# Moving the state update of a chunk behind its output projection

## The diff under test

The update of the state rows and the building of the diagonals for the next chunk become a function `state_rows`. The prefix stages call it where it stood. The main stages call it at the end of the chunk, after the `Wo` matmuls and the copy of their result. No operation is added or removed.

```diff
-            for r in range(NKC):
-                pS, w2 = rot2.next()
-                mm(pS[:, :], s_diag[:, r, :], s_S[:, r, :], start=True, stop=False,
-                   wait=w2 + ([(ve, dgv)] if r == 0 else []))
-                mm(pS[:, :], s_kgT[:, c, r, :],
-                   s_v[:, c, (r // 2) * 512:(r // 2 + 1) * 512],
-                   start=False, stop=True,
-                   wait=[tpms[r]] if c == 0 else [], inc=te)
-                dg_te[r] = (te, te.n)
-                s_op(lambda e, pS=pS, r=r: e.activation(
-                    out=s_S[:, r, :], in_=pS[:, :], func=ACT.Identity),
-                    wait=[dg_te[r]])
-                rot2.done(sc)
-            scpy = (sc, sc.n)
-            if c + 1 < NCH:
-                dgv = diag_build(c + 1)
+            def state_rows(c=c):
+                nonlocal scpy, dgv
+                for r in range(NKC):
...
+                scpy = (sc, sc.n)
+                if c + 1 < NCH:
+                    dgv = diag_build(c + 1)
+            if prefix:
+                state_rows()
             if not prefix:
                 s_op(lambda e: e.activation(
                     out=s_gsc[:, 84:88], in_=s_gsc[:, 80:84],
...
                 v_op(lambda e, c=c: e.tensor_copy(out=s_attn[:, c, :],
                      in_=pf1[:, :]), wait=[wom])
                 f1m = (ve, ve.n)
+                state_rows()
```

More of the change, by code:

```diff
@@ L771, in stage_DE @@
                                                 else []))
-            for r in range(NKC):
-                pS, w2 = rot2.next()
-                mm(pS[:, :], s_diag[:, r, :], s_S[:, r, :], start=True, stop=False,
-                   wait=w2 + ([(ve, dgv)] if r == 0 else []))
-                mm(pS[:, :], s_kgT[:, c, r, :],
-                   s_v[:, c, (r // 2) * 512:(r // 2 + 1) * 512],
-                   start=False, stop=True,
-                   wait=[tpms[r]] if c == 0 else [], inc=te)
-                dg_te[r] = (te, te.n)
-                s_op(lambda e, pS=pS, r=r: e.activation(
-                    out=s_S[:, r, :], in_=pS[:, :], func=ACT.Identity),
-                    wait=[dg_te[r]])
-                rot2.done(sc)
-            scpy = (sc, sc.n)
-            if c + 1 < NCH:
-                dgv = diag_build(c + 1)
+            def state_rows(c=c):
+                nonlocal scpy, dgv
+                for r in range(NKC):
+                    pS, w2 = rot2.next()
+                    mm(pS[:, :], s_diag[:, r, :], s_S[:, r, :], start=True,
+                       stop=False, wait=w2 + ([(ve, dgv)] if r == 0 else []))
+                    mm(pS[:, :], s_kgT[:, c, r, :],
+                       s_v[:, c, (r // 2) * 512:(r // 2 + 1) * 512],
+                       start=False, stop=True,
+                       wait=[tpms[r]] if c == 0 else [], inc=te)
+                    dg_te[r] = (te, te.n)
+                    s_op(lambda e, pS=pS, r=r: e.activation(
+                        out=s_S[:, r, :], in_=pS[:, :], func=ACT.Identity),
+                        wait=[dg_te[r]])
+                    rot2.done(sc)
+                scpy = (sc, sc.n)
[3 more added lines that the diff above has]
+                state_rows()
             if not prefix:
```

## What the kernel has to compute

```python
def step(S, inp):
    qb, kb, vb, bb = inp
    qg = qb * jnp.exp(bb) * scale
    kd = kb * jnp.exp(-bb)
    A = jnp.where(mask, jnp.einsum('bhtd,bhsd->bhts', qg, kd), 0.0)
    o = jnp.einsum('bhts,bhsv->bhtv', A, vb) + jnp.einsum('bhtd,bhdv->bhtv', qg, S)
    b_last = bb[:, :, -1:, :]
    kg = kb * jnp.exp(b_last - bb)
    S = S * jnp.exp(b_last[:, :, 0, :])[..., None] + jnp.einsum('bhtd,bhtv->bhdv', kg, vb)
    return (S, o)
...
o = o * jax.lax.rsqrt(jnp.mean(o * o, axis=-1, keepdims=True) + EPS) * rms_w
o = o.reshape(B, T, HEADS * HDV) * jax.nn.silu(x @ Wg)
return o @ Wo
```

## The kernel as it stood

| | before |
|---|---|
| measured times, us | 2762.93 and 2850.42 |
| profiled execution, its own time | 2760.92 us |
| span of its slowest core (core 5) | 2759.4 us |
| spans of all cores | 2734.9 to 2759.4 us |
| busy PE / DVE / ACT | 1544.4 / 951.5 / 881.2 us |
| mean granted TensorE clock, by core | 0.779 to 0.788 |
| chain that ended last | PE 50%, DVE 20%, DMA 11%, issue 8%, ACT 8% |

### Profiler output for the unedited kernel

How to read it: one execution, slowest core, us unless ns; L and a number is a source line. 1 busy time by engine, 2 the same in 40 slices (tenths; PEclk the granted TensorE clock), 3 DMA queues, 4 the chain that set the end, 5 groups by cost and what they waited for, 6 DMA issues and landing times.

```text
span 2759.4 us, 25315 instructions; the slowest of 8 cores (2734.9 to 2759.4 us)
## 1 busy us (share of the span) xinstructions
PE 1544.4 (56%) x6272; PEld 583.8 (21%) x6272; DVE 951.5 (34%) x2139; ACT 881.2 (32%) x1617; POOL 107.1 (4%) x152
## 2 busy tenths in 40 slices
PE   0291529253788156549776662199246556966850
PEld 0040104011333012213222220044112212322310
DVE  2433443243402333333245252421232332254253
ACT  1411632063123232204453433313322223533531
POOL 1000000000000000000010000000000001000000
PEclk9695859676899588869888875599667877988975
DMA  8041135122163201027373634034310004545213
GB/s 126 0 77 31 31 47 92 27 35 32 16 92 59 48 16 24 16 37 117 54 119 65 107 55 122 23 46 71 59 22 17 16 16 74 95 71 94 46 35 122
DMA packets 258284, 155.31 MB, mean 56 GB/s; under 512 B 173016, under 2 KB 242648, under 8 KB 258144
## 3 DMA queue, kind: packets, MB, share of 16 engines
q0 software_dynamic: 84576, 94.96, 22.0%
q1 hardware_dynamic: 168960, 41.96, 8.5%
q10 hardware_dynamic: 4608, 16.78, 1.8%
HBM read 198.04 MB, written 8.39 MB: 75 GB/s over the span
## 4 chain that ended last, share of the span: by engine, by line
PE 50%; DVE 20%; DMA 11%; issue 8%; ACT 8%; DVEq 2%; SPq 1%; ACTq 0%; POOL 0%; POOLq 0%
PE pa L291 20%; PE pb L291 19%; PE pf L291 7%; DVE s_bb L546 4%; DMA s_kgT<-s_kgs 3%; DMA s_gx<-x_tm 2%; DVE s_kgs L668 2%; DMA s_ogf<-s_ogc 2%; ACT s_sg L470 2%; DVEq L64 2%; PE pd L291 1%; PE pc L291 1%; DVE s_z L928 1%; DVE s_z L934 1%; DMA s_w<-W 1%
## 5 line engine op out<-in xcount | busy, mean ns | idle before, releaser
L291 PE MATMUL pa<-s_w,s_xn 128*128 128x512 bf16 x1280 | 330.8, 405 | 391.6 <-DVE s_v L638 239.8
L291 PE MATMUL pb<-s_w,s_xn 128*128 128x512 bf16 x1280 | 311.1, 387 | 4.4 <-DMA s_w<-W 4.4
L291 PEld LDWEIGHTS pa<-s_w,s_xn 128*128 128x128 bf16 x1280 | 124.6, 102 | 562.1 <-issue 441.1
L291 PE MATMUL pf<-s_w,s_ogf 128*128 128x512 bf16 x512 | 148.7, 462 | 123.2 <-DMA s_ogf<-s_ogc 123.2
L291 PE MATMUL pa<-s_w,s_hfm 128*128 128x512 bf16 x512 | 128.2, 396 | 74.5 <-DMA s_hfm<-s_h 64.6
L767 ACT ACTIVATE s_jb<-s_ogc 128x512 bf16<-128x512 bf16 x64 | 40.3, 629 | 393.9 <-DVE s_ogc L761 391.8
L291 PEld LDWEIGHTS pb<-s_w,s_xn 128*128 128x128 bf16 x1280 | 122.3, 100 | 164.0 <-issue 34.5
L546 DVE TENSOR_TENSOR_SCAN s_bb<-c_os,s_bb 128x128 f32<-128x128 f32 x256 | 108.8, 425 | 108.9 <-ACT s_bb L539 82.9
L848 DVE TENSOR_TENSOR s_mcol<-s_scol 128x8 f32<-128x8 f32 x16 | 2.7, 167 | 404.2 <-ACT s_jb L908 403.6
L291 PE MATMUL pb<-s_w,s_hfm 128*128 128x512 bf16 x512 | 123.0, 384 | 0.0
L668 DVE TENSOR_SCALAR s_kgs<-s_kd,s_eb 128x128 bf16<-128x128 bf16 x256 | 65.2, 255 | 166.3 <-DMA s_kgT<-s_kgs 107.7
(11 more groups left out here) (176 smaller groups left out, 2263.7 us busy)
## 6 DMA issues: line engine op xcount, KB each, us to landing
s_w<-W POOLq DMA_DIRECT2D x32, 1024.0 KB, 13.3
s_w<-Wv_p POOLq DMA_DIRECT2D x8, 1024.0 KB, 16.4
s_w<-Wv POOLq DMA_DIRECT2D x8, 1024.0 KB, 13.5
s_w<-Wg POOLq DMA_DIRECT2D x8, 1024.0 KB, 11.4
s_w<-Wo POOLq DMA_DIRECT2D x8, 1024.0 KB, 10.7
s_gx<-x_tm ACTq DMA_DIRECT2D x16, 512.0 KB, 4.2
out<-s_jf ACTq DMA_DIRECT2D x16, 512.0 KB, 2.9
s_xt<-xp_tm POOLq DMA_DIRECT2D x4, 1024.0 KB, 11.2
```

Source lines behind the costliest of these rows:

```text
L291: ret = e.matmul(out=o, lhsT=l, rhs=r, start=st, stop=sp)
```

## Forecast, written ahead of the run

No engine is full; one chain through all of them bounds a main chunk. Per stage 8 x 5.5 - 7 x 3.7 - 4.7 = 13.4 us, for two about 27 us off 2760.92: 2736 us, range 2708 to 2768.

## On the chip

Faster: a run takes 1.6% less time than it did.

The change made the kernel faster: the ratio of its time to that of the kernel before is 0.9844, with a 95% interval of 0.9816 to 0.9872. On 2763.39 us, the median before, that is 43 us (35 to 51). The profiled execution took 2719.69 us, against 2760.92. Some executions of either kernel have the cores of one die at a lower clock and are left out of the ratio; they lift the plain median of the kernel after to 2738.63 us.

What follows compares the result with a forecast made beforehand.

Steps and rivals of the forecast that it cites:

- The direction: Whole kernel: faster by about 27 us or 1%; chance of within 2% either way 0.89, faster by over 2% 0.07.
- the mechanism: Main chunks: Ln on ACT no longer waits behind eight state copies, while the rows now stand on TensorE before the next scores.
- The main cause: ACT in each of 16 main chunks: Ln can begin 5.5 us earlier, no longer behind the eight state copies.
- What the change costs: TensorE between Wo and the next o matmul: the rows add 3.7 us at each of 7 passages of a stage.
- The end of a stage: Behind a stage's last chunk, where the experts wait: the rows add 4.7 us.
- The clock: TensorE's 32 Wo matmuls: 9.54 us, 0.298 each against 0.215 at full clock, taken as unchanged.
- The way to the other side: Wo: clock falls for longer, 13.8 us instead of 9.54, costing 67 us less the 27, about 2800 us; no separate chance.
- from Ln to Wo: Ahead of Wo: TensorE still waits about 7.5 us for the DMA, taken as unchanged.

## Looking back

### Why the prediction was right

The prediction was 2736 us, about 27 us or 1% less than before, in a range of 2708 to 2768; the kernel took 2719.69 us in the profiled execution and became about 43 us faster, 1.56% (1.28 to 1.84%). The direction and the mechanism held. The size was too small by about a third, because two terms were sized too unfavourably. In what follows, a chunk is 128 tokens, of which two stages have 8 each, and the passage is the time from the copy of one chunk's Wo result to the first o matmul of the next. The o stretch goes from the first o matmul to the end of the squares, the Wo stretch from the first of the 32 Wo matmuls to the copy of their result.

**The main cause** of the faster time is that the norm's Ln on ACT no longer stands behind the eight copies of the state rows. It follows the last square after 0.1 us instead of about 5.6 (1.4 instead of 6.9 in the first chunk of a stage, where a table load of 1.28 us stands between, before and after): 88.5 us in sum over 16 chunks, where the prediction had 5.5 x 16 = 88. With eight useless copies put back ahead of Ln, and all else as after the change, the span went from 2718.0 to 2820.9 us, past the 2759.4 of before. DVE's building of the diagonals moved along with the copies; what that alone is worth, no run shows. The Trainium skill says in "PSUM — Partial Sum Buffer", section "Engine vs sequencer instructions", that ScalarE's queue is strictly first in, first out. The traces agree: before, Ln started at 1001.22 us although the last square was read out by 995.62.

**What the change costs.** The prediction put 3.7 us on each passage from one chunk to the next, because TensorE now has the state rows between Wo and the next scores: three at once, the others at the 0.69 us of ACT's copies. Measured were 53.2 us in 14 passages, 3.8 each (3.06 to 6.85). With the row matmuls alone put back in their old place, and their copies and the building of the diagonals left late, the passage was 3.06 us again and the kernel took 2658.20 us, 3.8% below before (0.9603 to 0.9637). So the later place on TensorE is no part of the gain; it hands back more than half of it.

**The end of a stage** was mis-sized: "4.7 behind its last chunk, where the experts wait". It took 2.4 and 2.7 us. The copy of the last Wo result (1.2 us), which TensorE's next work used to wait for, now runs beside the rows, and that next work starts without a wait behind the last row: 4.3 us behind the start of the copy, where it was 1.4. The prediction had counted the hidden copy in the passages and forgot it here. Another 0.3 to 0.5 us a stage came back in the small matmuls that follow. Together that is 4.3 us of the difference.

**The clock** was the other mis-sized term: the prediction said of Wo's 9.54 us "I take that as unchanged", and had no term at all for the o matmuls. Together they gave 12.7 us, 6.1 in the Wo stretch and 6.6 in the o stretch. Before, TensorE idled 2.79 us between scores and o, and in 7 of the 14 chunks behind the first of a stage the granted clock fell to 0.50, in four of them within that gap and in three 1.3 us behind the first o matmul. Windows of the kernel before around one gap of each kind (PEclk is the third number from the end; o starts at 989.23 and at 1048.62):

```profile
986.00:988.00 2.00, 0.45 (x8) 0.27 (x5) 1.62 (x3) 0.00 (x0) 0.00 (x0) 1.00 0.00 0
988.00:990.00 2.00, 0.77 (x2) 0.28 (x3) 0.78 (x3) 0.00 (x0) 0.00 (x0) 0.61 0.00 0
990.00:992.00 2.00, 2.00 (x6) 0.58 (x5) 0.69 (x1) 0.31 (x1) 0.00 (x0) 0.53 0.00 0
...
1048.00:1049.80 1.80, 1.18 (x6) 0.51 (x6) 0.49 (x2) 0.00 (x0) 0.00 (x0) 1.00 0.04 9
1050.00:1053.00 3.00, 2.58 (x7) 0.87 (x7) 1.68 (x3) 1.45 (x5) 0.00 (x0) 0.50 0.00 0
```

The same stretch of a chunk after the change, where the rows come ahead of the scores and the gap is 1.91 us:

```profile
1014.00:1016.00 2.00, 0.31 (x6) 0.14 (x3) 1.42 (x5) 1.10 (x2) 0.00 (x0) 1.00 0.00 0
1016.00:1018.00 2.00, 1.46 (x6) 0.51 (x6) 0.69 (x2) 0.00 (x0) 0.00 (x0) 1.00 0.00 0
```

Half of full clock is 1.2 GHz, and such an o stretch takes 6.4 us instead of 5.3. Filling the gap of the kernel before with eight useless matmuls made all 14 stretches 5.3 to 5.4 us long and the kernel 0.33% faster (0.20 to 0.46%); no other stretch changed by more than 0.7 us. So the 6.6 us gained in the o stretch are the clock. The 6.1 us in Wo are the clock too: its 32 matmuls start at half clock behind the DMA wait and end at full clock, and over the 16 chunks they stood at half clock for 72.6 us before and 60.3 after. Matmuls start 0.43 us apart there at half clock and 0.215 at full clock, so half of those 12.3 us is lost: 6.1 us. It is no chance of one core either, for on the mean of all eight the Wo stretch went from 151.4 to 143.9 us. Why the full clock came back sooner stays open; filling the gap ahead of o did not bring it (151.4 us again).

**The way to the other side** that the prediction named, all of Wo at half clock for 13.8 us, did not happen. TensorE's wait ahead of Wo grew only from 7.51 to 7.90 us in one chunk compared, and the clock had already been at its low level at the end of the old wait. Windows before the change, from within that wait into Wo, which starts at 1007.30:

```profile
1002.20:1012.30 10.10, 5.00 (x12) 1.75 (x13) 2.90 (x8) 0.00 (x0) 0.00 (x0) 0.50 0.26 52
1012.40:1013.00 0.60, 0.60 (x4) 0.26 (x3) 0.00 (x0) 0.00 (x0) 0.00 (x0) 1.00 0.00 0
```

After the change, where Wo starts at 1000.31:

```profile
997.30:1004.00 6.70, 3.69 (x9) 1.31 (x10) 1.26 (x4) 0.00 (x0) 0.00 (x0) 0.50 0.41 81
1004.10:1005.00 0.90, 0.90 (x6) 0.43 (x5) 0.00 (x0) 0.00 (x0) 0.00 (x0) 1.00 0.00 0
```

Even where the eight useless copies ahead of Ln stretched the wait to 13.75 us, Wo took 9.82: what brings the full clock back is Wo's own matmuls. "TensorE: Matmul & The Clock Gate" of the Trainium skill, section "What's actually happening", calls the throttled state the default that activity releases; the traces agree, with 0.50 in the wait and 1.00 from about 3.7 us into Wo in the chunk shown.

In sum: 88.5 (Ln) - 53.2 (passages) - 5.1 (ends of stages) + 12.7 (clock) - 1.3 (from Ln to Wo, which the prediction left as it was) = 41.6 us, against 41.4 us between the spans.

### What to carry to other kernels

When a short operation with a long chain behind it shares an in-order engine with bulk work that nobody needs soon, put the short one first; read the gain as the gap between its last input and its start, times the number of rounds. Move only the engines' queues that need it: here the late place of the state work on ACT and DVE was worth about 100 us, and moving TensorE's order along with it gave 61 of them back. And for every stretch that is moved, look at which idle gaps of TensorE it closes or opens, for the clock ahead of the next burst is a term of the sum.

### What was not expected of the hardware

A gap of 2.79 us between scores and o, ahead of which the matmuls had run at full clock, was enough in 7 of 14 chunks of the kernel before for the granted clock to fall to 0.50 in it or 1.3 us behind it, and in the other 7 it was not. With eight useless matmuls in the gap, which left 1.06 us of it, it happened in none; after the change, with 1.91 us, in 1, where the gap was 2.06 us. On all eight cores together it was 54 of 112 chunks before, 39 of 112 where the row matmuls alone were put back (2.79 us again), 0 of 112 with the filled gap, 1 of 112 after the change, and 0 of 112 with 1.91 us where the useless copies stood ahead of Ln. What decides between two chunks with the same gap isn't shown.

Matmuls spaced out by another engine can keep the clock. Where the row matmuls alone were put back, their last five pairs ran 0.69 us apart and ended 1.3 to 1.5 us ahead of Wo; in 7 of 16 chunks of the slowest core the clock was at 1.00 all through Wo and its 32 matmuls took 7.07 us, against 8.89 behind an unbroken wait of 7.90 and 9.82 behind one of 13.75. It is no sure means: in two other chunks of that run the wait ahead of Wo was only 0.7 us, the clock had fallen during the rows, and Wo took 8.9 and 9.0 us.
